# Gathered source rows by a compare of broadcast edge numbers instead of a built and transposed one-hot; all sum one-hots on ScalarE

## The edit

- The numbers of the edges inside their windows (`rel`) are transposed on TensorE once, in four sets, copied to bfloat16 by ScalarE and written to a DRAM table `rel_rows`, one row of 512 per block.
- For each block SyncE reads its row back to all 128 partitions (128 x 1 KB), four slots, on the same semaphore as the window. VectorE compares the row with the partition's own number and so writes the transposed float32 one-hot directly. The per-block transpose on TensorE and the PSUM copy on ScalarE are gone; VectorE now waits for the row's DMA, and TensorE may be up to four one-hots behind.
- ScalarE makes the sum one-hots of all 296 blocks (`by_scalar` is always true); VectorE makes none of them.
- In the opening the sort of group 0 goes in steps of at most 5 exchanges, not 8, and stands ahead of the pick one-hot. The load estimates are changed, so the sort steps' and hybrid blocks' places are computed anew.
- The loads of the weights and of the later edges are issued after the first windows.

```diff
 SLOTS = 4
 RING = 8
 ONES = 4
+ROWBLOCKS = P // T
 PULLS = 8
 PRIME = 6
 EPS = 1e-5
...
 
     step, j, load = {}, 0, 0
     for n in sort_names(0):
-        if is_fold(n) or load == 8:
+        if is_fold(n) or load == 5:
             j, load = j + 1, 0
         step[n] = j
         load += is_exchange(n)
...
 
 def by_scalar(i):
 
-    return i % 2 == 0
+    return True
 
 
 def vector_load(i):
 
     g = group_of(i)
-    load = 0.7 + 0.67 * (made(i + 1) - made(i)) + (0 if by_scalar(i) else 1.1) + 0.2 + (0.5 if unit(g) == 2 else 0)
+    load = 0.7 + 0.67 * (made(i + 1) - made(i)) + (0 if by_scalar(i) else 1.4) + 0.2 + (0.5 if unit(g) == 2 else 0)
     if g + 1 < GROUPS:
         load += sum(cost(n) for n, j in SORT_STEP[g + 1].items() if j == i - BEGIN[g])
     return load
...
 def tensor_load(i):
 
     g = group_of(i)
-    load = 0.7 + 2.3 * (made(i + 1) - made(i)) + (0.4 if g + 1 == GROUPS else 0)
+    load = 0.7 + 1.8 * (made(i + 1) - made(i)) + (0.4 if g + 1 == GROUPS else 0)
     if g + 1 < GROUPS:
         load += sum(0.5 for n, j in SORT_STEP[g + 1].items() if j == i - BEGIN[g] and is_fold(n))
     return load
...
     tables = [nc.dram_tensor(f"table{t}", [ROWS, D], F32, kind="Internal").ap() for t in range(T)]
     nodes1 = nc.dram_tensor("nodes1", [NP, D], F32, kind="Internal").ap()
     msgs = [nc.dram_tensor(f"msgs{g}", [SIZES[g] * SB, D], F32, kind="Internal").ap() for g in range(GROUPS)]
+    rel_rows = nc.dram_tensor("rel_rows", [-(-NA * T // P) * P, P], BF16, kind="Internal").ap()
     es_split = nc.dram_tensor("es_split", [NSPLIT * BASIS, EP], BF16, kind="Internal").ap()
 
     ctx = ExitStack()
...
         oh0 = [early(T * WIN0), early(T * WIN0), same[:, :, :, :].rearrange("p q t n -> p (q t n)")[:, 0:T * WIN0],
                hT[:, :, :, :].rearrange("p b c n -> p (b c n)")[:, 0:T * WIN0]]
         oh0 = [v.rearrange("p (t n) -> p t n", t=T) for v in oh0]
-        oh_b = hT[:, :, :, :].rearrange("p b c n -> p (b c n)")[:, T * WIN0:2 * T * WIN0].bitcast(BF16)\
-            .rearrange("p (q t n) -> p q t n", q=ONES, t=T)
+        row_b = hT[:, :, :, :].rearrange("p b c n -> p (b c n)")[:, T * WIN0:2 * T * WIN0].bitcast(BF16)\
+            .rearrange("p (q n) -> p q n", q=SLOTS)
+        turned = [oht[:, 0, :, :], oht[:, 1, :, :], oh[:, 0, :, :], oh[:, 1, :, :]]
+        row_sets = [range(0, 1), range(1, 5), range(5, 9), range(9, -(-NA // ROWBLOCKS))]
+        row_out = work[:, 0:row_sets[-1].stop * P // 2].bitcast(BF16).rearrange("p (c n) -> p c n", n=P)
         sq0 = same[:, :, :, :].rearrange("p q t n -> p (q t n)")[:, T * WIN0:2 * T * WIN0].rearrange("p (t n) -> p t n", t=T)
         iota0 = early(WIN0)
         pull_i = [early(COLS).bitcast(I32) for _ in range(2)]
...
             eng.dma_start(src_i[:, near], src[:, near]).then_inc(s_src0, 16)
             eng.dma_start(first_i[:, :], first).then_inc(s_edges0, 16)
             eng.dma_start(dst_i[:, near], dst[:, near]).then_inc(s_edges0, 16)
-            eng.dma_start(wgt[:, :], weight).then_inc(s_w, 16)
-            for cols in (far, rest):
-                eng.dma_start(dst_i[:, cols], dst[:, cols]).then_inc(s_edges, 16)
-                eng.dma_start(src_i[:, cols], src[:, cols]).then_inc(s_src, 16)
+            def edges_in():
+                eng.dma_start(wgt[:, :], weight).then_inc(s_w, 16)
+                for cols in (far, rest):
+                    eng.dma_start(dst_i[:, cols], dst[:, cols]).then_inc(s_edges, 16)
+                    eng.dma_start(src_i[:, cols], src[:, cols]).then_inc(s_src, 16)
+
             def weights_in():
                 for q in range(NSPLIT * NSPLIT):
                     eng.dma_start(w1s[q * BASIS:(q + 1) * BASIS, 0, :], w1).then_inc(s_wload, 16)
...
                     eng.wait_ge(s_pick, a - SLOTS + 1)
                 eng.dma_start(xwin[:, a % SLOTS, :], x[bass.ds(base, WIN), :]).then_inc(s_xwin[a % SLOTS], 16)
 
+            def rows_out(n):
+
+                sets, columns = row_sets[n], min(P, NA * T - row_sets[n].start * P)
+                eng.wait_ge(s_rowt, n + 1)
+                eng.dma_start(rel_rows[sets.start * P:sets.start * P + len(sets) * columns, :]
+                              .rearrange("(c q) n -> q c n", q=columns),
+                              row_out[0:columns, sets.start:sets.stop, :]).then_inc(s_rowout, 16)
+
+            def row(a):
+
+                eng.wait_ge(s_rowout, 16 * row_set(a) + 16)
+                eng.dma_start(row_b[:, a % SLOTS, :],
+                              rel_rows[a * T:(a + 1) * T, :].rearrange("c n -> (c n)").unsqueeze(0).to_broadcast([P, SB]))\
+                    .then_inc(s_xwin[a % SLOTS], 16)
+
             def hybrid_x(q):
                 base = eng.value_load(hb_i[0:1, q:q + 1], min_val=0, max_val=ROWS - HWIN * P)
                 eng.dma_start(hx[:, q * HWIN:(q + 1) * HWIN, :],
...
             eng.wait_ge(s_edges0, 32)
             for a in range(2):
                 window(a)
+            rows_out(0)
+            edges_in()
+            for a in range(2):
+                row(a)
 
             def feed(a):
                 if a + 2 < NA:
                     window(a + 2)
+                    row(a + 2)
                 if a > 0:
                     store(a - 1)
             for a in range(made(0)):
                 feed(a)
                 if a == 2:
                     weights_in()
+                if a == SIZES[0] // 2 + 4:
+                    for n in range(1, len(row_sets)):
+                        rows_out(n)
             for i in range(NA):
                 for n in pieces(i):
                     split_io(n % U, n // U)
+                if i == 40:
+                    eng.wait_ge(s_rowout, 16 * len(row_sets))
+                    eng.wait_ge(s_w2, 1)
                 if i >= 40 and i % 8 == 0 and i // 8 - 5 < PARTS:
                     nodes_in(i // 8 - 5)
                 for a in range(made(max(i - 1, 0)), made(i)):
...
                 nc.scalar.activation(gidx[:, k % SLOTS, :], ids[:, bass.ds(s * T, T)], ACT.Copy)\
                     .then_inc(L[n]["gidx"], 1)
 
-            def one_hot_out(a):
-                eng.wait_ge(s_oneps, a + 1)
-                if a >= 2:
-                    eng.wait_ge(s_pick, a - 1)
-                nc.scalar.activation(oht[:, a % 2, :, :], turn_ps[bank(a)], ACT.Copy).then_inc(s_onet, 1)
+            def row_copy(n):
+
+                sets, columns = row_sets[n], min(P, NA * T - row_sets[n].start * P)
+                eng.wait_ge(s_rowps, n + 1)
+                nc.scalar.activation(row_out[0:columns, sets.start:sets.stop, :].rearrange("p c n -> p (c n)"),
+                                     row_ps[n][0:columns, 0:len(sets) * P], ACT.Copy).then_inc(s_rowt, 1)
 
             def send(a):
                 eng.wait_ge(s_pick, a + 1)
+                if a == 0:
+                    eng.wait_ge(s_w, 16)
                 if a >= SLOTS:
                     eng.wait_ge(s_stored[a % SLOTS], 16 * (a // SLOTS))
                 for t in range(T):
-                    last = nc.scalar.activation(sent[:, a % SLOTS, t, :], pick_ps[bank(a)][:, t, :], ACT.Copy,
+                    last = nc.scalar.activation(sent[:, a % SLOTS, t, :], pick_ps[a % 2][:, t, :], ACT.Copy,
                                                 scale=wgt[:, (HB + a) * T + t:(HB + a) * T + t + 1])
                 last.then_inc(s_sent, 1)
 
...
                     .then_inc(s_oh0a, 1)
 
             def make(a):
-                if a < NA:
-                    one_hot_out(a)
                 if a > 0:
                     send(a - 1)
 
...
                     nc.scalar.activation(stat[:, 2, cols], stat[:, 1, cols], ACT.Sqrt, bias=eps[:, :], scale=1.0 / D)\
                         .then_inc(s_std, 1)
 
-            eng.wait_ge(s_w, 16)
+            row_copy(0)
             for a in range(made(0)):
                 clean(a)
                 make(a)
+                if a == SIZES[0] // 2 + 2:
+                    for n in range(1, len(row_sets)):
+                        row_copy(n)
             one_hots(0)
             for i in range(NA):
                 if i + 1 < NA and by_scalar(i + 1):
...
         def _(eng):
             eng.wait_ge(s_const, CONSTS)
 
-            def one_hot_turn(a):
-                eng.wait_ge(s_one, a + 1)
-                if a >= 2:
-                    eng.wait_ge(s_onet, bank_use(a))
-                for t in range(T):
-                    last = nc.tensor.transpose(turn_ps[bank(a)][:, t, :], oh_b[:, a % ONES, t, :], identb[:, :])
-                last.then_inc(s_oneps, 1)
+            def turn_rows(n):
+
+                columns = min(P, NA * T - row_sets[n].start * P)
+                for m, c in enumerate(row_sets[n]):
+                    at = HB * T + c * P
+                    last = nc.tensor.transpose(row_ps[n][0:columns, m * P:(m + 1) * P], rel[:, at:at + columns], ident[:, :])
+                last.then_inc(s_rowps, 1)
 
             def pick(a):
```

(24 more changed lines are left out.)

## What the kernel has to compute

```python
# x: (12500, 32), src, dst: (200000,), edge weights: (200000,)
# dst is sorted; src is random
def _L0_gnn_ref(features, row, col, edge_weight):
    gathered = features[col] * edge_weight[:, None]
    return jax.ops.segment_sum(gathered, row, num_segments=12500)

x = _layernorm(x + _L0_gnn_ref(x, src, dst, edge_weight))   # features[dst], summed by src
x = _layernorm(x + _L1_gnn_ref(x, src, dst, edge_attr_4, edge_attr_8, fc_w1, fc_w2))
#   an MLP on edge_attr_8 (8 -> 256 -> 256) gives each edge's weights for a product of
#   x[src] with edge_attr_4; the messages are summed by dst
```

## Where the time went without the edit

| quantity | value |
|---|---|
| time, median of 3 (lowest, highest) | 3815.34 us (3809.93, 3828.68) |
| profiled execution: its time, its span | 3822.72 us, 3820.9 us |
| busy over the span: PE, VectorE, ScalarE, GpSimd | 3109.8, 3112.1, 2659.9, 2682.9 us |
| busy from 0 to 1850 us: PE, VectorE, ScalarE, GpSimd | 1394, 1476, 1040, 1248 us |
| first and last indirect DMA of the first layer (L830) | starts at 105.19 us; the last 22 lie between 1700 and about 1728 us |
| undisturbed pace of these DMAs on GpSimd | 0.94 us each, 0.30 us between two |
| longest pause between them | 1376.7 to 1406.5 us |
| granted TensorE clock | full to 600 us, 0.50 of full from 650 to 900 us, 0.57 to 1.00 from there to 1750 us, full over most of the second layer |
| transposes of the pick one-hots (L1149), 200 to 1750 us | 143.2 us of PE |
| four VectorE instructions of a sum one-hot together (L1671) | 1.13 us |

### Profiler output for the unedited kernel

The page is one execution under the profiler, slowest core; times in us unless marked ns, Lnnn a source line. Parts: engine busy times, 40 slices in busy tenths (PEclk is TensorE's granted clock), DMA queues, the critical chain, the costliest instruction groups (busy, mean ns, idle before and its releaser), DMA issues. The chain is left out here.

```text
span 3820.9 us, 78303 instructions
## 1 busy us (share of the span) xinstructions
PE 3109.8 (81%) x19260; PEld 2312.0 (61%) x19322; DVE 3112.1 (81%) x7453; ACT 2659.9 (70%) x7966; POOL 2682.9 (70%) x2786
## 2 busy tenths in 40 slices
PE   7667698667778877787888888888888888888887
PEld 6445576445556553455666666666666666666666
DVE  6669998988788887775888888888888888888885
ACT  5555566545565655544888888888888888888883
POOL 0677776777677757772777777777777777777771
PEclk9999998555666667866999999999999999999996
DMA  2122222111111211113111111111111111111111
GB/s 56 39 39 48 46 53 50 34 37 38 35 36 39 39 31 33 25 25 72 29 26 29 29 29 25 29 29 29 29 26 29 29 29 26 28 29 29 29 26 22
DMA packets 264932, 129.51 MB, mean 34 GB/s; under 512 B 148272, under 2 KB 256248, under 8 KB 264712
## 3 DMA queue, kind: packets, MB, share of 16 engines
q0 software_dynamic: 88064, 45.26, 9.1%
q1 hardware_dynamic: 176648, 81.75, 8.2%
HBM read 94.53 MB, written 32.24 MB: 33 GB/s over the span
## 5 line engine op out<-in xcount | busy, mean ns | idle before, releaser
L843 POOL DMA_INDIRECT gat<-nodes,gidx x1568 | 1479.8, 944 | 534.8 <-issue 468.9
L1364 PE MATMUL ps_w<-w2s,hT 128*128 128x256 f32 x6272 | 1421.1, 379 | 2.5 <-DVE prod L1974 2.5
L1364 PEld LDWEIGHTS ps_w<-w2s,hT 128*128 128x128 f32 x6272 | 1192.4, 190 | 203.7 <-issue 3.2
L830 POOL DMA_INDIRECT gat<-msgs,sh_sb x592 | 599.4, 1013 | 337.0 <-issue 175.0
L830 POOL DMA_INDIRECT red<-msgs,sh_sb x592 | 598.1, 1010 | 192.2 <-issue 175.3
L1980 DVE TENSOR_REDUCE red<-prod 128x192 f32<-128x1536 f32 x392 | 682.7, 1742 | 0.2
L1050 ACT ACTIVATE hT<-ps_h 128x512 f32<-128x512 f32 x784 | 425.6, 595 | 247.8 <-PE ps_h L1353 227.5
L1158 PE MATMUL ps_w<-xwin,oht 128*128 128x32 f32 x2368 | 521.3, 382 | 22.3 <-ACT oht L931 14.8
L1158 PEld LDWEIGHTS ps_w<-xwin,oht 128*128 128x128 f32 x2368 | 508.9, 315 | 28.7 <-ACT oht L931 17.3
L1070 ACT ACTIVATE junk<-iota_sb,nrel 128x128 f32<-128x128 f32 x1568 | 497.2, 392 | 0.1
L1061 ACT ACTIVATE coef<-gat,sh_sb 128x32 f32<-128x32 f32 x1568 | 417.4, 344 | 0.0
(11 more groups left out here) (219 smaller groups left out, 4252.1 us busy)
## 6 DMA issues: line engine op xcount, KB each, us to landing
hs<-es_split SPq DMA_DIRECT2D x294, 96.0 KB
gat<-nodes,gidx POOLq DMA_INDIRECT x1568, 2.4
msgs<-comb SPq DMA_DIRECT2D x296, 64.0 KB
gat<-msgs,sh_sb POOLq DMA_INDIRECT x592
red<-msgs,sh_sb POOLq DMA_INDIRECT x592
es_split<-es_b SPq DMA_DIRECT2D x147, 64.0 KB
es_sb<-es SPq DMA_DIRECT2D x49, 128.0 KB
xwin<-x SPq DMA_DIRECT2D x296, 16.0 KB
```

What stands on the lines that cost most here:

```text
L830: nc.gpsimd.indirect_dma_start(out=pulled[q][:, t, :], out_offset=None, in_=msgs[g], in_offset=bass.IndirectOffsetOnAxis(ap=pull_i[g % 2][ ...
L843: nc.gpsimd.indirect_dma_start(out=gat[:, q, t, :], out_offset=None, in_=table, in_offset=bass.IndirectOffsetOnAxis(ap=gidx[:, q, t:t + 1] ...
L1364: last = nc.tensor.matmul(ps_w[:, at, t % 2 * HID:(t % 2 + 1) * HID], hT[:, k % 2, c, t * P:(t + 1) * P], w2s[:, c, :], start=(c == 0), st ...
```

## Expected

GpSimd's indirect DMAs were taken to bound the first layer. Gains of 40 us (group waits), 10 (short waits), 5 (opening) and 10 (disturbed DMAs), less 15 for row waits, made 50 us: 3765 us, range 3700 to 3825.

## On the chip

The edit cost 1.3% of the run time.

The changed kernel takes 3870.23 us (median of 4; 3864.89 to 3871.97) against 3816.53 us (4 runs): a ratio of 1.0133, 95% interval 1.0115 to 1.0152. By the ratio it is 51 us slower; 50 us faster had been forecast. Its profiled execution took 3871.97 us, with a span of 3870.1 us.

A forecast was written before the change was run, and what follows sets the result against it.

The forecast's parts named there:

- less 15 us for new waits of VectorE on the rows: First layer: new waits of VectorE on the rows would take 15 us off the summed gain.
- strongest rival: First layer: rows issued behind stores and split-attribute writes stall VectorE, steps stretch, about 3855 us; slower had chance 0.16.
- a load of ScalarE: First layer, within that rival: ScalarE needs about 5.5 us in a step with a hybrid block against GpSimd's 5.2.
- A second term: Opening, before GpSimd's first DMA: 5 us gained by shorter VectorE work, less one trip of rows through DRAM.
- GpSimd does set the pace of the first layer: First layer: GpSimd's 1184 indirect DMAs set the pace, 1555 us of roughly 1623 us from first to last.
- the waits at group starts: First layer, group starts: GpSimd's pauses for messages not yet stored would mostly vanish, a gain of 40 us.
- the short waits for TensorE: First layer: of some 25 us of GpSimd's short waits, 10 us would be gained.
- the DMAs themselves: First layer: less disturbed indirect DMAs of GpSimd would gain 10 us, of 80 us possible at the undisturbed pace.
- the 0.55 us reckoned: First layer, VectorE: pick one-hots might fall from 0.687 us to about 0.55 us each, some 40 us in all.

## Looking back

### Why the prediction was wrong

**The main cause.** The change put a DMA from DRAM, the block's row of edge numbers, into VectorE's path and asked for it too late. A row was issued only two blocks ahead: the row of block a+2 stands in SyncE's single order behind the store of block a-2, which waits until TensorE has picked that block and ScalarE has multiplied it by the weights. From the start of the issue to the start of a compare that stood waiting it took 3.2 us (the middle of 79 cases; half of them lie between 3.1 and 3.4), and VectorE waited 155.4 us for such rows. With rows asked for six blocks ahead, same traffic and same engine work, the waits fell to 5.3 us and the time from 3870 us (1.0133 of the kernel before) to 3781 us (0.9881). Even three ahead, in the same four slots, gave 3785 us (0.9889).

**Why a wait of VectorE moved GpSimd.** VectorE was 64 to 75% busy in this stage (stretches of 200 us from 200 to 1600), so a wait might seem free. It is not, as the engines form a ring: VectorE's compare, the sort work behind it, TensorE's transpose for that sort, TensorE's pick, ScalarE's multiply, SyncE's store, and only behind that store the next row. Between the issue before and their own, 66 of the 79 rows that VectorE waited for had SyncE standing at such a store for ScalarE, and 20 (15 of them among the 66) at the write of split edge attributes. In the timeline of the changed kernel at 650 us one 3.13 us wait of VectorE is followed by 5.62 us of TensorE standing at the sort's transpose, 7.22 us of ScalarE standing for the pick, and 6.10 us of GpSimd standing for TensorE's sums. The sorts and the messages of the next group then came late too: GpSimd waited 24.8 us for the sort before the third of the six groups of blocks (group 2; 6.1 us before the change) and 35.0 us for the messages of the fourth (11.6 before). With rows six ahead these two waits are gone, group 2 takes 210.8 us instead of 256.8 (225.3 before the change), and the last block is fetched 96.5 us earlier.

The Trainium skill gives on the page "DMA: Bandwidth & Descriptors", section "Anatomy of one DMA — SWDGE (gpsimd) path", a fit for DMAs that GpSimd issues: about 2.0 us plus the bytes over 436 GB/s, by which a row of 128 KB would take an estimated 2.3 us. These rows were issued by SyncE, and the traces here show the 3.2 us, issue included: of the same order, somewhat longer, and they do not show how it divides.

**The step that failed.** The forecast of 50 us of gain was a sum, and its term "less 15 us for new waits of VectorE on the rows" was far too small. By the kernel with rows asked for six blocks ahead, these waits and what they held up cost 89 us by the medians, and 96 us by the ratios and by the start of the last block. The prediction named as its strongest rival that rows would be issued behind stores and behind the writes of the split attributes, which is what happened, but coupled it with a load of ScalarE that did not slow the kernel, and gave slower a chance of 0.16 in all. The size of the risk could have been seen beforehand. In the kernel before, SyncE already stood 809.4 us in 268 stores for ScalarE's multiply, and the diff puts each row behind such a store. While group 2 is summed, 64 blocks are made in 36 steps, so that the four blocks between that store and the row are 2.25 steps, of which one passes before TensorE picks a block that VectorE has compared. Before the change a one-hot on VectorE waited for no DMA, only for a free buffer.

**The opening.** A second term had the wrong sign: the forecast was 5 us of gain before GpSimd's first DMA, and it came 20.1 us later. VectorE's wait for the transposes of the sort rose from 3.4 us (up to 105 us, before) to 34.4 us (up to 125 us). The timeline of the changed kernel shows why:

```profile
65.64 0.48 DVE L1615 TENSOR_SCALAR oh<-hT,prod 128x512 f32<-128x512 bf16 x1
...
66.18 1.78 PEld L1190 LDWEIGHTS ps_w<-xwin,oh 128*128 128x128 f32 x8 [2.65 <-DVE oh L1615]
66.18 1.92 PE L1190 MATMUL ps_w<-xwin,oh 128*128 128x32 f32 x8 [2.36 <-DVE oh L1615]
...
67.91 0.45 PE L1203 MATMUL ps_h<-ident,sh_sb 128*128 128x128 f32 x1
...
68.40 0.29 DVE L1670 COPY sh_sb<-ps_h 128x128 f32<-128x128 f32 x1 [2.27 <-PE ps_h L1203]
```

The sort is put ahead of the pick one-hot, so the compare starts only after the step's exchanges, TensorE's 1.9 us pick follows it, and the transpose that the next step of the sort needs stands behind that pick. With the opening put back as before (steps of eight exchanges and the one-hot first) VectorE's wait for these transposes fell to 2.8 us, GpSimd began at 111.5 us instead of 125.3, and the kernel took 3850 us (1.0059). The one-hot's place and the size of the steps were not tried apart. Some 6 us stay. The first compare starts at 15.8 us where the first one-hot before started at 7.3 us, which may be their cause; late rows in the rest of the opening are not, as GpSimd began at 112.4 us with rows six ahead too, although VectorE's waits on rows up to there fell from 34.9 to 11.8 us.

**What was right.** GpSimd does set the pace of the first layer, and lighter work around it does make its group waits vanish. With rows six ahead and the old opening the kernel took 3760 us, 0.9824 of the kernel before. There the terms of the sum other than the waits on rows come out nearly as forecast: of the waits at group starts (59.6 us before) 44 us went where 40 were expected, of the short waits for TensorE 14 where 10 were, the DMAs themselves took 22 us less where 10 were, and the opening lost 7 where it should have won 5. That this kernel's time is close to the 3765 us that were forecast is no success of the forecast, which was for the kernel with the late rows. From first to last block GpSimd then needs 1549 us against 1624 before; 1184 DMAs of 0.993 us with 0.30 us between them are 1531. ScalarE bore the added one-hots: returning half of them to VectorE made the changed kernel no faster (3887 us, 1.0148 against 1.0133), and with rows six ahead it was 11 us slower by the medians, within the noise. The compare at 0.485 us was even cheaper than the 0.55 us reckoned.

### What to carry to other kernels

When a change replaces on-chip work by a small DMA, the work saved is not the sum. Read how long the DMA takes from issue to use (3.2 us here), and which waits stand ahead of its issue in the issuing engine's order, those of other DMAs too: here the store of an earlier block. If such a wait is for work that comes behind the consumer of the same data a few blocks back, the DMA has joined a ring. Give the slot back as soon as its reader is done and ask for one block more ahead: here one block turned 1.3% slower into 1.1% faster. When two engines pass work back and forth (here a sort and its transposes), look at what the order on one puts in between on the other: with the one-hot ahead of the exchanges TensorE had done the pick when the transpose came due, with the one-hot behind them the pick stood in its way.

### What was not expected of the hardware

TensorE's granted clock stood at 0.50 of full, its level of 1.2 GHz, from 650 to 900 us in the kernel before, after a stretch (450 to 650 us) in which TensorE was busy for 173.9 of 200 us. In the changed kernel, with 127.2 of those 200 us, it stayed full to about 1050 us and was 0.58 from 1050 to 1500 us (window view of each kernel, last columns: granted clock, DMA share, GB/s):

```profile
650.00:900.00 250.00, 159.80 (x942) 117.45 (x941) 214.49 (x847) 126.16 (x350) 189.26 (x163) 0.50 0.18 36
```

```profile
650.00:900.00 250.00, 142.13 (x768) 103.73 (x767) 177.16 (x714) 156.18 (x416) 159.65 (x138) 1.00 0.28 61
```

The slower kernel thus had the faster clock there. In group 2 (474 to 732 us), where the changed kernel lost most, its clock was full, as it was over the same stretch with rows six ahead, so the clock explains neither that loss nor what asking earlier gave back. What the lower clock cost in the later groups no run here separates.
